# Four GNN layers on 8 cores: mask and bias rows spread by TensorE, a new load order, weights split in ten pieces, and a new order on every engine

### What does this kernel compute?

```python
def L0(x, mask, adj, W):                      # attention
    s = (x @ W) @ x.T * adj
    return softmax(where(mask, s, -1e30)) @ x
def L1(x, adj, w, b):                         # graph convolution
    return adj @ (x @ w) + b
def L2(x, adj, ...):                          # conv, message passing, GRU gates
    h = relu(bn1(conv1d(x.T, conv1_w)))       # 1 tap
    h = bn2(conv1d(h, conv2_w, pad=8))        # 17 taps
    x_conv = relu(h + x.T).T
    s = x @ w_se.T + b_se                     # 3 numbers a node
    A = exp(-squared_distances(s)) * adj
    x_nmp = A @ relu(x @ w_msg.T + b_msg)
    gi = concat(x_conv, x_nmp) @ w_ih.T + b_ih
    gh = x @ w_hh.T + b_hh
    r, z = sigmoid(gi_r + gh_r), sigmoid(gi_z + gh_z)
    return (1 - z) * tanh(gi_n + r * gh_n) + z * x
def L3(x, adj, W, b):                         # normalised graph convolution
    d = adj.sum(-1) ** -0.5
    return relu((adj * d[:, None] * d) @ (x @ W.T + b))
for layer in (L0, L1, L2, L3):
    x = layernorm(x + layer(x))
```

### What does the change do?

- The mask is loaded as one row of 2,048 integers into the place of group 3's data on one partition. VectorE turns it into zeros and ones, TensorE spreads each 512 of them over 128 partitions by a product with a row of ones, and ScalarE writes them out, times 1e30. The bias rows are loaded and spread in the same way. Before, both were loaded with a broadcast to all partitions. Group 3's load waits until VectorE has read the mask.
- Group 0 comes in one load of 1,024 KB instead of four of 256 KB; the convolution weights are loaded after it and most of the matrices, ahead of group 1.
- The weights are split in ten pieces instead of five. VectorE makes the low parts of conv1 and of the taps, GpSimd those of the tap sums and of the gates. The tap sums are made in two pieces.
- The lists of stages of TensorE, ScalarE, VectorE and GpSimd stand in a new order.

```diff
-CHUNKS = [(U_CONV1, U_CONV2), (U_CONV2, U_CONV2 + EVEN_TAPS), (U_CONV2 + EVEN_TAPS, U_IH_CONV),
-          (U_SUM, UNITS), (U_IH_CONV, U_SUM)]
+U_ODD = U_CONV2 + 1
+PIECES = [(U_CONV1, 1, 1), (U_CONV2, 5, 2), (U_CONV2 + 10, 4, 2), (U_ODD, 4, 2), (U_ODD + 8, 4, 2),
+          (U_SUM, 4, 1), (U_SUM + 4, 4, 1), (U_IH_CONV, 3, 1), (U_IH_NMP, 3, 1), (U_HH, 3, 1)]
+CONV1, EVEN_A, EVEN_B, ODD_A, ODD_B, SUM_A, SUM_B, GATES_A, GATES_B, GATES_C = range(len(PIECES))
...
+        def split_ready(eng, i):
+
+            eng.wait_ge(s_whi, i + 1)
+            if i < FIRST_OF_SUMS:
+                eng.wait_ge(s_wlo, i + 1)
+            else:
+                eng.wait_ge(s_wlo_pool, i - FIRST_OF_SUMS + 1)
...
+            sp.dma_start(mask_row, mask_d).then_inc(s_mask_in, 16)
+            sp.dma_start(rows_in[:, :], rows_d).then_inc(s_rows_in, 16)
             sp.dma_start(w0[:, :], w0_d).then_inc(s_w0, 16)
-            load(XT, 0)
+            load(0)
+            sp.dma_start(matrices[:, 0:4 * P], matrices_d[:, 0:4 * P]).then_inc(s_matrices, 16)
+            sp.dma_start(staging[:, 0:U_IH_CONV * P], conv_d).then_inc(s_conv_w, 16)
             sp.dma_start(vecs[:, :], vecs_d).then_inc(s_vecs, 16)
...
+            sp.dma_start(matrices[:, 4 * P:4 * P + SE], matrices_d[:, 4 * P:4 * P + SE]).then_inc(s_w_se, 16)
+            load(1)
+            sp.dma_start(staging[:, U_IH_CONV * P:U_SUM * P], gates_d).then_inc(s_gates_w, 16)
+            load(2)
+            sp.wait_ge(s_mask_bits, 1)
+            load(3)
...
+            def spread_mask(g):
+
+                if g == 0:
+                    pe.wait_ge(s_one_row, 1)
+                    pe.wait_ge(s_mask_bits, 1)
+                pe.matmul(mask_bank(g)[:, :], one_row[:, :], mask_bits[:, g * W:(g + 1) * W], start=True, stop=True).then_inc(s_maskps, 1)
+
+            def spread_rows():
+
+                pe.wait_ge(s_rows_in, 16)
+                pe.wait_ge(s_one_row, 1)
+                pe.wait_ge(s_mask, 1)
+                pe.matmul(mask_bank(0)[:, 0:3 * P + SE], one_row[:, :].bitcast(F32), rows_in[:, :], start=True, stop=True).then_inc(s_rowsps, 1)
...
-            interp(0, 2); interp(2, 4); scores(0, 2); scores(2, 4); turn_prob(0, 2); turn_prob(2, 4); attend(0, 2)
-            attend(2, 4); interp(4, 8); centred_weights(); scores(4, 8); aggregate(0, 2); aggregate(2, 4); weigh1(0, 2)
-            weigh1(2, 4); interp(8, 12); turn_prob(4, 8); attend(4, 8); turn_x2(0); scores(8, 12); conv1(0); message(0)
-            turn_prob(8, 12); taps(0, 0, 4); attend(8, 12); aggregate(4, 8); turn_v(0); taps(0, 4, 6); weigh1(4, 8)
...
+            spread_mask(0); spread_mask(1); spread_mask(2); spread_mask(3); spread_rows(); interp(0, 2); interp(2, 4)
+            scores(0, 2); scores(2, 4); turn_prob(0, 2); turn_prob(2, 4); attend(0, 2); attend(2, 4); interp(4, 8)
+            aggregate(0, 2); aggregate(2, 4); weigh1(0, 2); weigh1(2, 4); scores(4, 8); interp(8, 12); scores(8, 12)
+            centred_weights(); turn_x2(0); turn_prob(4, 8); conv1(0); attend(4, 8); message(0); taps(0, 0, 4)
+            taps(0, 4, 6); turn_prob(8, 12); turn_v(0); taps(0, 6, 10); attend(8, 12); distance(0); taps(0, 10, 16)
...
+            def take_mask(g):
+                act.wait_ge(s_maskps, g + 1)
+                act.mul(mask_add[:, g * W:(g + 1) * W], mask_bank(g)[:, :], MASKED).then_inc(s_mask, 1)
...
-            take_inter(0, 2); take_inter(2, 4); exps(0, 2); exps(2, 4); take_probT(0, 2); take_probT(2, 4)
-            take_inter(4, 8); take_agg(0, 2); take_agg(2, 4); exps(4, 8); high_parts(0); high_parts(1); high_parts(2)
...
+            take_mask(0); take_inter(0, 2); take_mask(1); take_inter(2, 4); exps(0, 2); take_probT(0, 2); exps(2, 4)
+            high_parts(CONV1); take_mask(2); take_probT(2, 4); high_parts(EVEN_A); high_parts(EVEN_B); high_parts(ODD_A)
+            take_rows(); take_mask(3); take_inter(4, 8); take_agg(0, 2); take_agg(2, 4); take_inter(8, 12); exps(4, 8)
+            take_x2T(0); high_parts(ODD_B); high_parts(SUM_A); take_probT(4, 8); shift_x2T(0); take_h1(0)
...
+            def low_parts(i):
+
+                dve.wait_ge(s_whi, i + 1)
+                if i == CONV1:
+                    dve.wait_ge(s_maskps, GROUPS)
+                dve.tensor_tensor(units(w_lo, i), units(staging, i), units(w_hi, i).bitcast(F32), ALU.subtract).then_inc(s_wlo, 1)
...
+            def masked_keys():
+
+                dve.wait_ge(s_mask_in, 16)
+                dve.tensor_scalar(mask_bits, mask_row, 0, None, ALU.is_equal).then_inc(s_mask_bits, 1)
...
-            mask_terms(0, 2); mask_terms(2, 4); logits(0, 2); logits(2, 4); centre_matrix()
-            residual0(0, 2); residual0(2, 4)
-            moments(0, 0)
-            norm0(0, 2); norm0(2, 4); take_centred(); mask_terms(4, 8); logits(4, 8); residual1(0, 2); residual1(2, 4)
-            moments(1, 0)
-            norm1(0, 2); norm1(2, 4); residual0(4, 8); low_x2T(0); moments(0, 1); mask_terms(8, 12)
...
+            masked_keys(); centre_matrix(); logits(0, 2); logits(2, 4); residual0(0, 2); residual0(2, 4); moments(0, 0)
+            norm0(0, 2); norm0(2, 4); residual1(0, 2); residual1(2, 4); moments(1, 0); logits(4, 8); norm1(0, 2)
+            norm1(2, 4); low_parts(CONV1); low_parts(EVEN_A); low_parts(EVEN_B); low_x2T(0); logits(8, 12); low_h1(0)
+            take_emb(0); bias_msg(0); residual0(4, 8); take_centred(); low_parts(ODD_A); moments(0, 1); low_parts(ODD_B)
...
-            clear(); affine_forms(); root_norm(0, 0); bias_x1(0, 2); bias_x1(2, 4); root_norm(1, 0); low_parts(0)
-            low_parts(1); tap_sums(); low_parts(2); root_norm(0, 1); low_parts(3); distance_rows(0); low_parts(4)
...
+            clear(); tap_sums(SUM_A); affine_forms(); root_norm(0, 0); bias_x1(0, 2); bias_x1(2, 4); root_norm(1, 0)
+            tap_sums(SUM_B); low_parts(SUM_A); distance_rows(0); low_parts(SUM_B); root_norm(0, 1); low_parts(GATES_A)
...
```

More of the change, by code:

```diff
@@ L210, in four_gnn_layers @@
         s_conv_w, s_gates_w = sem("s_conv_w"), sem("s_gates_w")
-        s_first = [sem(f"s_first{kind}") for kind in range(4)]
         s_in = [sem(f"s_in{g}") for g in range(GROUPS)]
-        s_mask_in = [sem(f"s_mask_in{g}") for g in range(GROUPS)]
+        s_mask_in, s_rows_in, s_w_se = sem("s_mask_in"), sem("s_rows_in"), sem("s_w_se")
+        s_one_row, s_mask_bits, s_maskps, s_rowsps = sem("s_one_row"), sem("s_mask_bits"), sem("s_maskps"), sem("s_rowsps")
         s_wsum, s_whi, s_wlo = sem("s_wsum"), sem("s_whi"), sem("s_wlo")
+        s_wlo_pool = sem("s_wlo_pool")
         s_centre, s_w3ps, s_w3c = sem("s_centre"), sem("s_w3ps"), sem("s_w3c")
@@ L303, in inside, with loaded, units @@
             return tile[:, :, :, PAD // 2:PAD // 2 + PHASE]
-        def loaded(eng, kind, g):
-            eng.wait_ge(s_in[g] if g else s_first[kind], 16)
+        def loaded(eng, g):
+            eng.wait_ge(s_in[g], 16)
+        def units(tile, i):
+            first, count, step = PIECES[i]
+            return tile.rearrange("p (u c) -> p u c", c=P)[:, first:first + (count - 1) * step + 1:step]
+        def split_ready(eng, i):
[4 more added lines that the diff above has]
+                eng.wait_ge(s_wlo_pool, i - FIRST_OF_SUMS + 1)
         def free(eng, sema, value):
@@ L317, in _, with load @@
         def _(sp):
[L318 to L322, removed]
+            def load(g):
+                sp.dma_start(inputs[:, g, :, :].rearrange("p k c -> p (k c)"), inputs_d[g * P:(g + 1) * P, :]).then_inc(s_in[g], 16)
+            sp.dma_start(mask_row, mask_d).then_inc(s_mask_in, 16)
+            sp.dma_start(rows_in[:, :], rows_d).then_inc(s_rows_in, 16)
             sp.dma_start(w0[:, :], w0_d).then_inc(s_w0, 16)
-            load(XT, 0)
+            load(0)
+            sp.dma_start(matrices[:, 0:4 * P], matrices_d[:, 0:4 * P]).then_inc(s_matrices, 16)
+            sp.dma_start(staging[:, 0:U_IH_CONV * P], conv_d).then_inc(s_conv_w, 16)
             sp.dma_start(vecs[:, :], vecs_d).then_inc(s_vecs, 16)
[L328 to L340, removed]
+            sp.dma_start(matrices[:, 4 * P:4 * P + SE], matrices_d[:, 4 * P:4 * P + SE]).then_inc(s_w_se, 16)
[4 more added lines that the diff above has]
+            load(3)
             for a, b in BACK:
@@ L413, in turn_x2 @@
             def turn_x2(g):
+                if g == 0:
+                    pe.wait_ge(s_rows, 1)
                 free(pe, s_nmphi, g)
@@ L434, in message @@
             def message(g):
+                if g == 0:
+                    pe.wait_ge(s_w_se, 16)
                 pe.wait_ge(s_h1, g + 1)
@@ L465, in taps @@
             def taps(g, first, last):
+                starts = {0: EVEN_A, 5: EVEN_B, EVEN_TAPS: ODD_A, EVEN_TAPS + 4: ODD_B,
+                          EVEN_TAPS + ODD_TAPS: SUM_A, EVEN_TAPS + ODD_TAPS + 4: SUM_B}
                 for k in range(first, last):
+                    if g == 0 and k in starts:
+                        split_ready(pe, starts[k])
                     if k < EVEN_TAPS:
```

(70 more changed lines are left out.)

100 lines of the change are left out of this document (41 added, 59 removed).

### What does the profiler show before the change?

The page is one execution under the profiler, slowest core; times in us unless marked ns, Lnnn a source line. Parts: engine busy times, 40 slices in busy tenths (PEclk is TensorE's granted clock), DMA queues, the critical chain, the costliest instruction groups (busy, mean ns, idle before and its releaser), DMA issues.

```text
span 158.3 us, 2604 instructions; the slowest of 8 cores (155.4 to 158.3 us)
## 1 busy us (share of the span) xinstructions
PE 123.6 (78%) x799; PEld 110.6 (70%) x799; DVE 94.3 (60%) x311; ACT 78.2 (49%) x179; POOL 82.4 (52%) x160
## 2 busy tenths in 40 slices
PE   0446278347799999999999999999999999972400
PEld 0344247236589899889999889998889899961400
DVE  0014655599865741939851688854469935795451
ACT  3006014904796145696164797434884167640602
POOL 6320060598589199244744278837348663324330
PEclk9999999995558999999999999999999999997555
DMA  1788779940000000000000000000001000100011
GB/s 37 130 182 165 254 251 336 367 188 4 2 0 2 0 0 4 0 0 0 6 0 0 0 0 4 0 0 0 6 0 68 0 2 4 66 0 0 0 66 66
DMA packets 3181, 8.75 MB, mean 55 GB/s; under 512 B 480, under 2 KB 992, under 8 KB 2656
## 3 DMA queue, kind: packets, MB, share of 16 engines
q1 hardware_dynamic: 3168, 8.60, 18.5%
HBM read 7.55 MB, written 1.05 MB: 54 GB/s over the span
## 4 chain that ended last, share of the span: by engine, by line
PE 60%; DVE 14%; DMA 8%; issue 6%; SPq 4%; ACT 3%; POOL 2%; ACTq 0%; DVEq 0%; POOLq 0%
DMA inputs<-in_inputs 8%; PE ps_n L355 5%; PE ps_n L357 5%; PE ps_n L356 5%; PE ps_r L355 4%; PE ps_r L357 4%; PE ps_r L356 4%; DVE x L794 4%; PE ps L462 2%; DVE gn L956 2%; PE ps L440 2%; DVE stats L776 2%; PE ps L404 2%; PE ps L397 2%; PE ps L371 2%
## 5 line engine op out<-in xcount | busy, mean ns | idle before, releaser
L1105 POOL TENSOR_SCALAR var<-mv 128x4 f32<-128x4 f32 x16 | 4.1, 254 | 37.9 <-DVE mv L786 37.5
L355 PE MATMUL ps_n<-h_hi,w_hi 128*128 128x256 f32 x72 | 22.2, 308 | 0.0
L356 PE MATMUL ps_n<-h_lo,w_hi 128*128 128x256 f32 x72 | 21.0, 292 | 0.0
L357 PE MATMUL ps_n<-h_hi,w_lo 128*128 128x256 f32 x72 | 21.0, 291 | 0.0
L725 ACT ACTIVATE x<-res,shift,rstd 128x128 f32<-128x128 f32 x38 | 15.7, 485 | 4.0 <-POOL shift L1110 4.0
L1108 POOL TENSOR_TENSOR rstd<-var,half 128x4 f32<-128x4 f32 x16 | 17.3, 1083 | 0.0
L356 PEld LDWEIGHTS ps_n<-h_lo,w_hi 128*128 128x128 f32 x72 | 14.2, 197 | 0.1
L357 PEld LDWEIGHTS ps_n<-h_hi,w_lo 128*128 128x128 f32 x72 | 14.2, 197 | 0.0
L355 PEld LDWEIGHTS ps_n<-h_hi,w_hi 128*128 128x128 f32 x72 | 14.1, 196 | 0.1
L1093 POOL TENSOR_TENSOR w_lo<-staging,w_hi 128x1152 fp32r<-128x1152 f32 (+2 forms) x5 | 10.4, 2094 | 1.3 <-ACT w_hi L603 1.3
L776 DVE BATCH_NORM_STATS2 stats<-res 128x6 f32<-128x128 f32 x48 | 10.7, 281 | 0.4
(11 more groups left out here) (250 smaller groups left out, 399.1 us busy)
## 6 DMA issues: line engine op xcount, KB each, us to landing
inputs<-in_inputs SPq DMA_DIRECT2D x3, 1024.0 KB, 19.0
staging<-in_conv SPq DMA_DIRECT2D x1, 1152.0 KB, 17.2
inputs<-in_inputs SPq DMA_DIRECT2D x4, 256.0 KB, 7.5
mask_in<-in_mask SPq DMA_DIRECT2D x4, 256.0 KB, 16.4
out<-x SPq DMA_DIRECT2D x3, 256.0 KB, 2.0
staging<-in_gates SPq DMA_DIRECT2D x1, 576.0 KB, 18.7
matrices<-in_matrices SPq DMA_DIRECT2D x1, 257.5 KB, 9.0
out<-x SPq DMA_DIRECT2D x2, 128.0 KB, 1.7
```

Of the source, the lines that this page charges most:

```text
L355: pe.matmul(ps, wh, hi, start=start, stop=False)
L356: pe.matmul(ps, wh, lo, start=False, stop=False)
L357: return pe.matmul(ps, wl, hi, start=False, stop=stop)
L1105: pool.tensor_scalar(var[i][:, c], mv[i][:, c, 1], 1.0, 4 * EPS if i == 2 else EPS, ALU.mult, ALU.add).then_inc(s_var[i], 1)
```

### How fast was the old version?

| what | before |
|---|---|
| median of 3 runs | 160.18 us (158.84 to 160.39) |
| the profiled execution | 160.12 us, span of its slowest core 158.3 us |
| spans of the 8 cores | 155.4 to 158.3 us |
| PE (TensorE matmul) busy | 123.6 us, 78% |
| DVE (VectorE) busy | 94.3 us, 60% |
| POOL (GpSimd) busy | 82.4 us, 52% |
| ACT (ScalarE) busy | 78.2 us, 49% |
| moved by DMA | 8.75 MB |

### What was predicted before the run?

TensorE was taken as nearly always busy once its taps run, so only the front before the first tap could move the end: 160.2 - 8 (earlier taps) - 2 (half clock) + 1 (collisions, mask products, waits), or 151 us; range 146.5 to 156.5 us.

### Faster or slower?

The edit saved 2.7% of the run time.

| what | before | after |
|---|---|---|
| median of the timed runs | 159.51 us (158.29 to 160.39, 4 runs) | 155.23 us (154.53 to 155.39, 4 runs) |
| ratio of the times, 95% interval | 1 | 0.9732 (0.9684 to 0.9781) |
| span of the slowest core, profiled | 158.3 us | 153.5 us |
| first filter tap of group 0, on that core | 44.70 us | 38.64 us |
| from the first tap to the end of the span | 113.6 us | 114.9 us |

What follows compares the result with a forecast made beforehand.

Steps and rivals of the forecast that it cites:

- The mask wait gives 1 us: Front, group 0's logits: masks hold them until 11.28 us; as single rows, with group 0 landing at 8 us, about 1 us gained.
- the slower path that the prediction named against itself: Group 0 lands near 12 us, VectorE's splits delay groups 1 and 2, TensorE stalls: about 163 us; slower by over 1% 0.03.
- Layer 1 of group 0 no longer behind group 1: 2.6 us: Front, norm0's end to residual1: aggregate and residual1 come first, needing about 2 us instead of 4.6 us; 2.6 us gained.
- norm1 without GpSimd's splits beside it: 4 us: Front, group 0's norm1: 5.61 us against norm0's 1.55 us; GpSimd's splits beside it go to VectorE behind it, 4 us gained.
- norm1 to the first tap, 0.5 us shorter: Front, norm1's end to first tap, 8.3 us: score products leave (2 us off), VectorE's splits come in (1.5 us on).
- The 1.5 us set for VectorE's splits: Between norm1's end and the first tap: splits moved to VectorE were claimed to add 1.5 us.
- The half clock costs 2 us less: TensorE's dense stretch: starting it earlier shortens the half clock (0.50 with 3.36 busy of 4 us), some 2 us gained.
- The dense part and the tail keep their length, since their work is the same: From the first tap to the end: length should stay the same, as the work does.
- The allowance of 1 us for collisions and mask products: About 1 us lost to GpSimd's tap sums and splits colliding with VectorE, four mask products, and taps waiting on later pieces.

### Why was the prediction right about the gain and wrong about its size?

Forecast were 151 us and a range of 146.5 to 156.5 us; the kernel takes 155.23 us, near the slow end of the range. The direction and the main place were right; the gain, 4.3 us, was a little under half of the 9.2 us that were forecast. In what follows norm0 and norm1 are the layer norms of group 0 behind layers 0 and 1, and residual1 is the sum that ends its layer 1.

**The main cause.** The first filter tap of group 0, behind which TensorE is nearly always busy, came at 38.64 us instead of 44.70 us on the slowest core, and the part behind it grew from 113.6 to 114.9 us. Three parts of the change carry the earlier tap, each undone alone in the changed kernel (155.23 us): with the weights' low parts made by GpSimd again, beside VectorE's norm, the tap came at 42.30 us and the kernel took 158.96 us; with masks and bias rows loaded by broadcast again, 40.79 us and 157.93 us; with group 1's scores and logits ahead of group 0's layer 1, 40.18 us and 157.18 us. In all three the rest stayed at 115.0 to 115.3 us, so what the tap loses, the end loses. The three losses of the tap (3.7, 2.2 and 1.5 us) sum to more than the 6.1 us that it gained, which fits with the 2.1 us that norm0's later start took back, told below. The earlier tap was worth this only with the new order behind it: with the old order there the kernel took 159.21 us, and TensorE waited 3.71 us for group 1's norm. In part that wait comes of the mixture: the new order among group 0's taps starts group 1's layer 1 later behind the first tap, 9.0 us instead of 4.3.

**"The mask wait gives 1 us."** This step failed. Group 0 was taken to land at 8 us; its first product waited for data until 10.29 us, between that and the 12 us of the slower path that the prediction named against itself, and the logits started at 13.30 us, 1.6 us later than before. Another delay on the way (a GpSimd tap sum beside VectorE's logits, where one mask addition took 1.02 us instead of 0.29) made norm0 2.1 us late. Over all eight cores, group 0's first product went from 5.2 to 6.2 us, to 8.1 to 10.3 us. Loading group 0 in four pieces brought it to 7.7 us on most cores and the first tap to 37.81 us, and gave a time that can't be told from the change's (154.69 us): there TensorE's spreading of the bias rows holds the product back until 7.7 us, and VectorE's wait for the matrices the logits until 11.6 us. So of this loss a part is the single load and a part the new stages ahead. The single rows did matter, but by another way than the one named: with them the convolution weights are there at 14.54 us and not at 17.77 us, and a split and a tap sum of these weights stand in the lists of ScalarE and GpSimd ahead of norm0, which with the broadcasts starts 1.2 us later. That is the part of the tap's 2.2 us that the rows trace; VectorE's mask terms, back in its list in that kernel, are in the rest.

**"Layer 1 of group 0 no longer behind group 1: 2.6 us."** Right. Norm0's end to residual1 went from 4.6 to 1.9 us, 2.7 us gained.

**"norm1 without GpSimd's splits beside it: 4 us."** Right, a little large: 5.61 us went to 2.20 us. A tap sum of GpSimd, 1.26 us long, still runs beside it; on the three cores where this sum fell on group 1's logits, norm1 took 1.1 us. The Trainium skill states in GPSIMD Engine Reference, section 8, that GpSimd shares its SBUF interfaces with VectorE and contends with VectorE's instructions in a two-port mode or with two SBUF inputs. The traces agree: the instruction that adds the mask, with two inputs from SBUF, went from 0.29 to 1.62 us beside GpSimd's splits, and a product with one input from PSUM stayed at 0.68 us. The norm's instructions, which were held too, read one tensor from SBUF (and two columns of scalars); in which mode they ran no run here shows.

**"norm1 to the first tap, 0.5 us shorter."** Mis-sized: 8.1 us (8.3 in the prediction, from the chain's view) went to 6.0 us, 2.1 us gained. The 1.5 us set for VectorE's splits was not to be paid, as they ran while ScalarE copied x2 (1.61 us from 32.59 us on, and ScalarE's second copy was through at 34.17 us).

**"The half clock costs 2 us less."** The trace shows it: the first 8 us of the taps ran at 1.00 instead of 0.75 of full clock.

**"The dense part and the tail keep their length, since their work is the same."** This is the step that failed most. At the better clock the part behind the first tap should have shrunk by 2 us, and it grew by 1.3. About 0.8 us of these 3.3 us is a transposition of group 2's probabilities that moved behind the first tap. The waits of TensorE that the profile names there hardly changed, from 2.5 to 2.8 us. What grew are small delays between products: between 10 and 90 us behind the first tap they sum to 3.5 to 3.8 us after and to 1.3 to 1.5 us before, by the core, and none after is above 0.4 us. What causes them stays open. One named wait, 0.80 us ahead of the last group's message products, was cut to 0.33 us by moving three stages, and the time stayed at 155.22 us: a wait for a later operand of the last group (y, what layer 3 starts from) grew from 0.18 to 1.11 us. That the same work in another order need not keep its length shows also where the new late order was put on the old front: that kernel took 165.55 us, 6 us more than before. TensorE there makes group 3's scores directly ahead of the stage that wants their probabilities and waits 1.92 us, and its clock has a mean of 0.61 over the 4 us behind that wait.

**The allowance of 1 us for collisions and mask products** was of the right kind (the tap sum beside the logits cost 0.7 us) and too small for all that was lost.

So the sum was: 6.1 us for the tap instead of 8, and 1.3 us lost behind it instead of 2 won and 1 lost; that is 4.8 us by the spans of the two profiled executions, and 4.3 us by the medians. The tap's 6.1 us in turn are 2.7, 3.4 and 2.1 us won at the three places, less 2.1 us for norm0's later start.

### What carries over to other kernels?

A static order of stages on several engines and the times at which data arrives are one design. Here the late order on the old front cost 6 us, the new front with the old late order gained nothing that could be measured, and both together gained 4.3 us; so a part tried by itself says little of what it is worth in the whole. When two orders are joined, look at the join first: in both mixed kernels TensorE waited where one order asks for work that the other places later. When a front is made shorter, look for the stages that stand behind the saved time and ask whether their inputs come earlier too. And a load that no one waits for at its own place can still be on the chain, when the first user of it stands in an engine's list ahead of chain work.

### What did the runs show of the hardware?

- An engine can be held back by another with which it shares no data, here by 2.6 to 5.6 times: the four norm instructions of VectorE took 1.55 us alone, 3.97 and 5.61 us beside GpSimd's subtractions and sums, and a mask addition 1.62 us instead of 0.29. The rows show a hold and not a slower pace: with the splits by GpSimd again, the second, third and fourth norm instruction start at 32.92, 34.14 and 35.36 us, and GpSimd's instructions end at 32.91, 34.14 and 35.36 us.
- A row of 2,048 integers on one partition takes VectorE 1.81 us, and was there at 2.50 us of the span:

```profile
2.50 1.81 DVE L856 TENSOR_SCALAR w_lo<-inputs 1x2048 fp32r<-1x2048 int32 x1 [2.50 <-DMA inputs<-in_mask]
```

- Loads reached 317 GB/s between 8 and 12 us of the kernel after, and 186 GB/s in the same stretch before, with broadcasts and 256 KB pieces. The pieces aren't what makes the difference: with group 0 in four pieces again and no broadcast it was 312 GB/s, with one piece and the broadcasts again 128 GB/s. The stretches' last columns are DMA share and GB/s. Of before, then of after:

```profile
8.00:12.00 4.00, 1.87 (x9) 1.57 (x8) 0.72 (x3) 0.38 (x1) 0.99 (x6) 1.00 0.88 186
```

```profile
8.00:12.00 4.00, 1.71 (x4) 1.22 (x5) 0.23 (x1) 0.48 (x2) 0.00 (x0) 1.00 1.00 317
```

- The cores of one execution differ by more than many a change: after, the first product starts between 8.11 and 10.29 us and the first tap between 35.39 and 38.64 us, by the core. Half a microsecond in the front of one core's trace tells nothing.
